# Eight more landing places for adjacency pieces, with the MLP weights landing later in the place of their low parts

## What was changed

The places in use before the ring grow from 10 to 14 for the first block (`adj_last`, over the room of `w1l` and `w1h`), and pieces 16 to 19 of the second block get places there as well, two in `adj_more` and two in `adj_last`. The weight chunks are no longer loaded into `xrows` but straight into the room of `w1l` and `w2l`, all eight of fc1 after the fourteenth piece has been made into bytes, those of fc2 one a slot in the second block. All splits move to the slots 0 to 13 of the second block; the fc1 bias products on TensorE move from slots 5 to 12 of the first block to its slots 8 to 15. The table work (`uv_rows`, `parts`) of the first block is spread over more slots.

```diff
-    EARLY = 10
+    EARLY = 14
+    STOCK = 20
...
+    W1_ORDER = (0, 2, 4, 6, 1, 3, 5, 7)
+    SPLIT_AT = ((0,), (2,), (4,), (6,), (1,), (3,), (8,), (5, 9), (7, 10), (11,), (12,), (13,), (14,), (15,))
...
+            adj_last = staged.enter_context(nc.sbuf_tensor("adj_last", [P, 4, 2048], I32))
...
+            w2_raw = raw.enter_context(nc.sbuf_tensor("w2_raw", [P, HC, D], F32))
+            w1_raw = raw.enter_context(nc.sbuf_tensor("w1_raw", [P, KC, HID], F32))
...
+        def adj_at(q):
+
+            if q < 6:
+                return uv_words[:, 2048 * q:2048 * q + 2048]
+            if q < 10:
+                return adj_more[:, q - 6, :]
+            if q < 14:
+                return adj_last[:, (q - 8) % 4, :]
+            if 16 <= q < 18:
+                return adj_more[:, q - 16, :]
+            if 18 <= q < STOCK:
+                return adj_last[:, q - 16, :]
+            return adj_ring[:, q % RING, :]
...
@@ sync engine (DMA queue)
-            sp.wait_ge(x_turned, 60)
-            for j in range(4):
-                load_w(j)
-            load_early(7)
+            for i in range(7, 12):
+                load_early(i)
             sp.wait_ge(wh_ready, NBL)
...
-            for i in range(8, EARLY):
+            for i in range(12, EARLY + RING):
                 load_early(i)
...
+            sp.wait_ge(bytes_ready, 8)
+            for q in (16, 17):
+                load_early(q)
+            sp.wait_ge(mask_step, 2)
+            load_srows(1)
+            sp.wait_ge(bytes_ready, 12)
+            for q in (18, 19):
+                load_early(q)
+            sp.wait_ge(bytes_ready, 14)
+            for c in W1_ORDER:
+                load_w(c)
+            for q in (20, 21):
+                sp.wait_ge(bytes_ready, q - 5)
+                load_piece(1, q - 16)
+            load_x(0, 0)
...
                     ahead(n, j, last)
+                    if first and j < 8:
+                        load_w(8 + j)
...
@@ ScalarE, first and second block
-                if w_chunk(0, j) is not None:
-                    split_high(w_chunk(0, j))
...
-                if w_chunk(1, j) is not None:
-                    split_high(w_chunk(1, j))
+                for c in splits(j):
+                    split_high(c)
...
@@ TensorE
             for b in range(16):
-                if 5 <= b <= 12:
-                    fc1_bias(b - 5)
-                if b == 4:
+                if b >= 8:
+                    fc1_bias(W1_ORDER[b - 8])
+                if b == 8:
                     pe.wait_ge(s_landed, 16)
...
                 if j == 8:
-                    pe.wait_ge(w_low, 8)
+                    pe.wait_ge(w_low, SPLIT_ORDER.index(6) + 1)
                 if j == 9:
                     pe.wait_ge(c1_ready, 1)
-                    pe.wait_ge(w_low, 16)
+                if j >= 9:
+                    pe.wait_ge(w_low, SPLIT_ORDER.index(j - 1) + 1)
                 slot(1, j, halves=1)
```

More of the change, by code:

```diff
@@ L83, in gat_layer @@
     EARLY_TURN = {8: 0, 13: 1}
-    EARLY_SIGNS = {10: 0, 11: 1, 13: 2, 14: 3}
+    EARLY_SIGNS = {11: 0, 12: 1, 13: 2, 14: 3}
     BYTES = 2
@@ L87, in gat_layer, with splits @@
     CR = 4
-    def w_chunk(n, j):
-        return {(0, j): j - 4 for j in range(4, 16)}.get((n, j), {(1, j): 11 + j for j in range(1, 5)}.get((n, j)))
+    W1_ORDER = (0, 2, 4, 6, 1, 3, 5, 7)
+    SPLIT_AT = ((0,), (2,), (4,), (6,), (1,), (3,), (8,), (5, 9), (7, 10), (11,), (12,), (13,), (14,), (15,))
+    SPLIT_ORDER = [c for at in SPLIT_AT for c in at]
+    def splits(j):
+        return SPLIT_AT[j] if 0 <= j < len(SPLIT_AT) else ()
     def act_chunks(n, b):
@@ L112, in gat_layer @@
             whs = prep.enter_context(nc.sbuf_tensor("whs", [P, NT, F], F32))
-            adj_more = prep.enter_context(nc.sbuf_tensor("adj_more", [P, EARLY - 6, 2048], I32))
+            adj_more = prep.enter_context(nc.sbuf_tensor("adj_more", [P, 4, 2048], I32))
             xT = prep.enter_context(nc.sbuf_tensor("xT", [P, 4, 512], F32))
             fcs = prep.enter_context(nc.sbuf_tensor("fcs", [P, D], F32))
+        with ExitStack() as staged:
+            staged.enter_context(nc.sbuf_tensor("below_staged", [P, 12288], F32))
+            adj_last = staged.enter_context(nc.sbuf_tensor("adj_last", [P, 4, 2048], I32))
+        with ExitStack() as raw:
+            raw.enter_context(nc.sbuf_tensor("below_raw", [P, 8192], F32))
+            w2_raw = raw.enter_context(nc.sbuf_tensor("w2_raw", [P, HC, D], F32))
+            w1_raw = raw.enter_context(nc.sbuf_tensor("w1_raw", [P, KC, HID], F32))
         h2 = sb("h2", [P, 2, 2, KC, 256], F32R)
@@ L119, in gat_layer @@
         w1l = sb("w1l", [P, KC, HID], F32R)
+        w1h = sb("w1h", [P, KC, HID], F32R)
         uv = sb("uv", [P, NT, 2 * PART], BF16)
-        w1h = sb("w1h", [P, KC, HID], F32R)
         fch = sb("fch", [P, D], F32R)
@@ L170, in gat_layer, with w_of, adj_landed @@
         uv_words = uv[:].rearrange("p t c -> p (t c)").bitcast(I32)
-        def adj_early(i):
-            return uv_words[:, 2048 * i:2048 * i + 2048] if i < 6 else adj_more[:, i - 6, :]
+        def w_of(j):
+            return w1_raw[:, j // 2, 512 * (j % 2):512 * (j % 2) + 512] if j < 8 else w2_raw[:, j - 8, :]
+        def adj_at(q):
[10 more added lines that the diff above has]
+            return adj_ring[:, q % RING, :]
+        def adj_landed(q):
+            if q >= STOCK or EARLY <= q < EARLY + RING:
+                return piece_landed[q % RING], 64 * (1 if q < STOCK else (q - STOCK) // RING + 2)
+            return early_landed[q if q < EARLY else q - RING], 64
         wx = m_f[:, :, :].rearrange("p a b -> p (a b)")[:, 0:KC * 66].rearrange("p (c f) -> p c f", c=KC)
@@ L229, in gat_layer @@
         out_biased = sem("out_biased")
-        early_landed = [sem(f"early_landed{i}") for i in range(EARLY)]
+        early_landed = [sem(f"early_landed{i}") for i in range(STOCK - RING)]
         first_s_stored = sem("first_s_stored")
@@ L258, in gat_layer @@
         x_landed = sem("x_landed")
-        w_landed = [sem(f"w_landed{i}") for i in range(4)]
+        w_landed = [sem(f"w_landed{i}") for i in range(16)]
         w_high = sem("w_high")
@@ L281, in adj_quarters, with load_early @@
                     yield q, adj[bass.ds(n * 512 + (i % SUB) * P, P), col:col + 512].rearrange("(g r) c -> r g c", r=Q)
[L283 to L287, removed]
             def load_piece(n, i, quarters=(0, 1)):
+                at = adj_at(16 * n + i)
                 for q, rows in adj_quarters(n, i, quarters):
-                    sp.dma_start(adj_ring[Q * q:Q * q + Q, i % RING, :].rearrange("r (g c) -> r g c", g=4), rows)\
-                      .then_inc(piece_landed[i % RING], 16)
+                    sp.dma_start(at[Q * q:Q * q + Q, :].rearrange("r (g c) -> r g c", g=4), rows)\
+                      .then_inc(adj_landed(16 * n + i)[0], 16)
+            def load_early(q):
+                load_piece(q // 16, q % 16, (0, 2, 1, 3))
             def load_srows(n):
@@ L303, in s_rows_of, with load_w, load_x @@
                     s_tab[Q * q:Q * q + Q, 4 * b0:4 * b1].rearrange("p (b k) -> p b k", k=4)
+            def load_w(j):
+                src = fc1_wT[P * (j // 2):P * (j // 2) + P, 512 * (j % 2):512 * (j % 2) + 512] if j < 8 \
+                    else fc2_wT[P * (j - 8):P * (j - 8) + P, :]
+                sp.dma_start(w_of(j), src).then_inc(w_landed[j], 16)
+            def load_x(m, p):
+                sp.dma_start(xnext[:, :, :],
+                             x[bass.ds(m * 512 + p * 256, 256), :].rearrange("(t p) d -> p t d", p=P))\
+                  .then_inc(x_landed, 16)
             sp.dma_start(cst[:], columns).then_inc(const_landed, 16)
@@ L339, in _ @@
                 sp.dma_start(*s_rows_of(q, 0 if q else 4, 16)).then_inc(s_stored, 16)
-            for i in range(8, EARLY):
+            for i in range(12, EARLY + RING):
                 load_early(i)
-            for i in range(EARLY, EARLY + RING):
-                load_piece(0, i, (0, 2, 1, 3))
             sp.wait_ge(s_stored, 64)
             sp.dma_start(snat, s_dram.rearrange("a (t p) -> (a t) p", p=P)).then_inc(s_landed, 16)
[L347 to L350, removed]
+            sp.wait_ge(bytes_ready, 8)
[13 more added lines that the diff above has]
+            load_x(0, 0)
             def store(m, p):
@@ L356, in ahead @@
             def ahead(n, j, last=False):
-                if not (last and j >= 8 or n == 0 and j + 8 < EARLY + RING):
+                if not (last and j >= 8 or 16 * n + j + 8 < STOCK + RING):
                     due = 16 * n + (j + 9 - RING)
@@ L361, in ahead @@
                     load_piece(n + (j + 8) // 16, (j + 8) % 16)
-                if j == 4 and not last:
+                if j == 4 and n and not last:
                     made = 32 * n + 2
@@ L366, in ahead @@
                     load_srows(n + 1)
[L369 to L378, removed]
+            for j in range(14, 16):
                 ahead(0, j)
```

(65 more changed lines are left out.)

## The program it belongs to

```python
h = _layernorm(x, ln1_g, ln1_b)
Wh = h @ W                                   # 8192 x 64
f_src = Wh @ a[:F_OUT, 0]
f_dst = Wh @ a[F_OUT:, 0]
e = f_src[:, None] + f_dst[None, :]
e = jnp.where(e >= 0, e, ALPHA * e)
att = jax.nn.softmax(jnp.where(adj > 0, e, MASK_VAL), axis=1)   # adj: 8192 x 8192 int32
x = x + (att @ Wh) @ fc_w.T + fc_b
h2 = _layernorm(x, ln2_g, ln2_b)
m = jax.nn.gelu(h2 @ fc1_w.T + fc1_b, approximate=False)
return x + m @ fc2_w.T + fc2_b
```

## The kernel as it stood

| | before |
|---|---|
| time, median of 3 | 1689.84 us (1688.09 to 1692.94) |
| profiled execution: time, span | 1691.95 us, 1690.0 us |
| TensorE busy | 1630.7 us, 96% |
| VectorE busy | 1259.2 us, 75% |
| ScalarE busy | 1189.7 us, 70% |
| HBM read | 311.41 MB |
| mean rate of all DMA | 196 GB/s |

### One profiled run, no edit

The page is one execution under the profiler, slowest core; times in us unless marked ns, Lnnn a source line. Parts: engine busy times, 40 slices in busy tenths (PEclk is TensorE's granted clock), DMA queues, the critical chain, the costliest instruction groups (busy, mean ns, idle before and its releaser), DMA issues.

```text
span 1690.0 us, 34508 instructions
## 1 busy us (share of the span) xinstructions
PE 1630.7 (96%) x14153; PEld 1503.2 (89%) x14153; DVE 1259.2 (75%) x2383; ACT 1189.7 (70%) x1517; POOL 69.8 (4%) x169
## 2 busy tenths in 40 slices
PE   9986779999999999999999999999999999999988
PEld 9976769999999999999999999999999999999977
DVE  7689778778777878677777778777787778786642
ACT  3569777777786777777777777777777767777322
POOL 1110000000000000000000000000000000000000
PEclk9998889999999999999999999999999999999999
DMA  9997998988888888998888888988888888888010
GB/s 233 239 228 182 263 244 205 213 202 201 207 207 209 204 199 198 213 209 204 205 204 202 211 208 190 214 201 214 202 201 206 205 214 195 204 197 198 26 38 26
DMA packets 175501, 330.49 MB, mean 196 GB/s; under 512 B 21168, under 2 KB 21360, under 8 KB 173296
## 3 DMA queue, kind: packets, MB, share of 16 engines
q1 hardware_dynamic: 104688, 198.24, 47.8%
q10 hardware_dynamic: 70656, 130.06, 34.1%
HBM read 311.41 MB, written 16.81 MB: 194 GB/s over the span
## 4 chain that ended last, share of the span: by engine, by line
PE 88%; DMA 5%; DVE 3%; ACT 3%; issue 1%; SPq 0%; ACTq 0%; POOL 0%; DVEq 0%
PE acc L758 19%; PE acc L760 19%; PE turn L802 7%; PE turn L804 7%; PE turn L803 7%; PE rowp L815 7%; PE rowp L814 7%; PE rowp L813 7%; DMA adj_ring<-in_adj 3%; PE rowp L701 2%; PE turn L791 2%; PE turn L683 1%; DMA work<-in_x 1%; ACT byte_ring L562 1%; PE turn L781 1%; DMA f_src_rows<-sd_tab 1%
## 5 line engine op out<-in xcount | busy, mean ns | idle before, releaser
L758 PE MATMUL acc<-uv,edges 128*128 128x195 bf16 x4096 | 742.2, 251 | 16.5 <-DVE edges L1039 10.2
L760 PE MATMUL acc<-uv,signs 128*128 128x195 bf16 x4096 | 740.1, 251 | 0.0
L562 ACT ACTIVATE byte_ring<-adj_ring 128x2048 int8<-128x2048 int32 x246 | 467.0, 1899 | 42.3 <-DVE edges L1013 21.7
L758 PEld LDWEIGHTS acc<-uv,edges 128*128 128x128 fp8e4 x4096 | 407.7, 100 | 80.7 <-issue 60.5
L572 ACT ACTIVATE signs<-srows,sd_tab 128x512 int8<-128x512 f32 x549 | 433.2, 868 | 20.6 <-PE acc L760 20.6
L760 PEld LDWEIGHTS acc<-uv,signs 128*128 128x128 fp8e4 x4096 | 406.1, 99 | 1.0
L604 ACT ACTIVATE m_f<-turn,c 128x256 f32<-128x256 f32 x256 | 121.1, 473 | 361.6 <-PE turn L804 361.6
L802 PE MATMUL turn<-h,w1h 128*128 128x256 f32 x1024 | 302.3, 295 | 0.6 <-DVE h L1135 0.6
L804 PE MATMUL turn<-h,w1l 128*128 128x256 f32 x1024 | 288.7, 282 | 0.0
L803 PE MATMUL turn<-h,w1h 128*128 128x256 f32 x1024 | 288.6, 282 | 0.0
L1140 DVE TENSOR_TENSOR m_l<-m_f,m_h 128x256 fp32r<-128x256 f32 x256 | 107.8, 421 | 182.1 <-ACT m_h L605 182.1
(11 more groups left out here) (124 smaller groups left out, 1490.9 us busy)
## 6 DMA issues: line engine op xcount, KB each, us to landing
adj_ring<-in_adj SPq DMA_DIRECT2D x496, 256.0 KB, 4.1
adj_ring<-in_adj ACTq DMA_DIRECT2D x488, 256.0 KB, 5.2
xnext<-in_x SPq DMA_DIRECT2D x32, 512.0 KB, 7.0
out_rows<-xrows SPq DMA_DIRECT2D x32, 512.0 KB, 6.2
adj_ring<-in_x SPq DMA_DIRECT2D x28, 256.0 KB, 12.3
uv<-in_adj SPq DMA_DIRECT2D x24, 256.0 KB, 14.2
srows<-f_src_rows SPq DMA_DIRECT2D x16, 256.0 KB, 6.3
adj_more<-in_adj SPq DMA_DIRECT2D x16, 256.0 KB, 11.8
```

Source lines behind the costliest of these rows:

```text
L562: act.activation(byte_ring[:, at, :].bitcast(I8), adj_ring[:, slot, :], ACT.Sign, scale=-1.0, bias=0.5)\
L758: pe.matmul(acc[:, s, 0:PART], eb[:, (b // 4) % 2, b % 4, P * s:P * s + P, k], uv[:, c, 0:PART], start=(c == 0), stop=(c == NT - 1), skip_ ...
L760: mm = pe.matmul(acc[:, s, PART:2 * PART], sbm[:, b % CR, P * s:P * s + P, k], uv[:, c, PART:2 * PART], start=False, stop=(c == NT - 1), s ...
```

## A guess before measuring

Transfers were taken to bound the kernel from 160 to 240 us. Idle transfer time filled (9 - 5 = 4 us), some 3 us of easier first block and 1 to 2 us of TensorE clock gave about 8 us: 1682 us, 1671 to 1690.

## Measured

The edit hardly moved the run time (+0.32%).

| | before | after |
|---|---|---|
| time, median of 10 | 1690.24 us | 1695.59 us (1693.32 to 1700.28) |
| ratio | 1 | 1.0032, 95% interval 1.0022 to 1.0043 |
| span of the profiled execution | 1690.0 us | 1694.5 us |
| mean rate of all DMA, 100 to 260 us | 228 GB/s | 219 GB/s |

The kernel became slower by 0.32%, where a gain of about 8 us was forecast; the measured time lies above the forecast range. Both kernels move 330.49 MB.

What follows compares the result with a forecast made beforehand.

Steps and rivals of the forecast that it cites:

- The transfers bound the kernel from 160 to 240 us: From about 160 to 240 us: DMA engines full, share 1.01 with 268 GB/s, TensorE busy 15.5 of 20 us.
- The change fills the transfer time that was idle from 120 to 160 us: From 120 to 160 us: eight more places let the queue use 9.2 us of transfer time thrown away.
- The weights another 2 us behind the fourteenth sign pass: First block, weight loads: a 2 us gap in the transfers, part of the 5 us taken off the 9 us filled.
- The sum of the gain: Up to 240 us: 4 us of filled transfer time, some 3 us of easier first block, 1 to 2 us of TensorE clock.
- An easier first block, for some 3 us: First block: splits leave ScalarE and VectorE, the latter its limit until 160 us, for some 3 us.
- ScalarE and the moved splits allow no more than about 8 us: ScalarE needs 3.6 us a slot, plus the moved splits in the second block, which caps the gain at about 8 us.
- The other outcome: First block, ninth step: TensorE stalls some 10 us for fc1 weights, not won back, 1697 us; slower had chance 0.07.

## Review

### Why the prediction was wrong

**The main cause.** The change made TensorE wait 23.9 us, in the middle of the first block, for the first fc1 weight chunk. TensorE runs its instructions in order, and stood from 147.8 us on. The chunk's place was free only after the fourteenth piece had been made into bytes, at 152.95 us (5.2 us of the wait); the chunk was issued at 154.93 us (2.0 us) behind 4 MB of stocked adjacency pieces and landed 16.7 us later. With the same change and the bias products that read the chunk moved to the second block, the kernel took 1682.95 us, 0.54% (0.42 to 0.67) below the kernel before instead of 0.32% above it. With the products left in place and the wait shortened to 10.5 us (the fc1 chunks issued before the last two stocked pieces) or 12.4 us (issued on the other queue) it took 1686.48 and 1685.94 us, 0.31% and 0.34% below. So the part of the wait beyond ten to twelve microseconds cost most of the loss. Whether the rest cost anything is not settled: the traced executions of these three kernels end the second block within 0.3 us of each other (277.65 to 277.94 us), the medians of the last two lie some 3 us above the first's.

**"The transfers bound the kernel from 160 to 240 us": right for the kernel before.** The chain of waits went there through the landing of ring pieces. In the kernel after it does so only from 202 us on; before that it goes through the landing of the weight chunk, until 171.67 us, and then through TensorE's and ScalarE's work.

**"The change fills the transfer time that was idle from 120 to 160 us": right from 140 to 160 us, but it does not bring time by itself.** There the DMA share rose from 0.65 to 1.07. But a wait of TensorE also holds the places of ScalarE's sign chunks, and ScalarE frees the landing places: it stood for 20.3 us. When it went on, it had the stocked pieces to work through first, and the queue was idle for 11.8 us from 180 to 200 us, against the 7.0 us that had been filled. That idle time is not the measure of the loss either: with the wait shortened to 10.5 us the queue was still idle for 10.0 us in this stretch, and the time fell by some 0.6% all the same.

**"The weights another 2 us behind the fourteenth sign pass": the step that failed.** The sum of the gain counted 2 us for the weights, as a gap in the transfers, and nothing for TensorE's wait on them. The 2 us were right for the issue (152.95 to 154.93 us). But the sum took issue for landing, 16.7 us apart, and counted the delay as a gap in the transfers alone, not as a wait of the engine that needs the data: that was 23.9 us. The DMA engines were full in those 16.7 us, share 1.06 to 1.07, so a view of DMA idle time shows nothing wrong there; the transfers stand idle only from about 190 us on.

The Trainium skill, in "DMA: Bandwidth & Descriptors", section "Queues, rings and completion order", says that each DMA engine takes a queue's descriptors in the order of its ring and turns between the queues it has work for, packet by packet. The measurements fit that: 16.7 us with 4 MB issued ahead on the same queue, 6.9 us with 2 MB less, and 8.6 us on the other queue, where the chunk does not stand behind the pieces in one ring but shares the engines with them (DMA share 1.07).

**"An easier first block, for some 3 us": the direction was right, the size far off.** The forecast gave 3 us to the splits leaving ScalarE and VectorE. The kernel before had besides a wait of the same kind as the new one, 11.2 us of TensorE in the fifth step of the first block for the table of row scores, a 32 KB load issued behind adjacency pieces, which took 13.7 us to land. The change moved that table to the ninth step, and from 120 to 140 us TensorE did 132 matmuls instead of 88. The forecast did not see it. Without the new wait the first block ended at 182.8 us instead of 197.7, some 15 us earlier, of which 7.4 us were left at the end of the second block (277.9 instead of 285.3 us). No run separates the table's move from the splits' and the products'.

**"ScalarE and the moved splits allow no more than about 8 us": neither shown nor refuted.** With the splits all in the second block and the bias products late the kernel gained 0.54% (0.42 to 0.67), 7 to 11 us. So without the wait the gain comes out near the 8 us of the forecast, but that ScalarE set it is not shown: it was busy 12.1 of 20 us from 180 to 200 us there.

**The other outcome was named and given too small a chance.** The forecast's own way to a slower kernel was this wait, priced at some 10 us that aren't won back, with an end at 1697 us, at a chance of 0.07. That the end came out near (1695.59 us) is luck: the wait was 23.9 us, more than twice the price, and most of it was made up for elsewhere, in the easier first block and in slack behind the wait. The step at which TensorE reads the chunk, the pass that frees its place and the 4 MB issued ahead of it can all be read in the program; with them the chance should have been far higher.

**What stays open.** Cutting the stock back to the first block, with the bias products late, cost 2.6 us with overlapping intervals, so what the four places for the second block are worth is not settled. Nor is what the last ten to twelve microseconds of the wait cost, nor what part of the chunk's 8.6 us on the other queue is sharing with the pieces in flight and what part the landing itself.

### What to carry to other kernels

When a queue is given room to run ahead, everything issued behind the stock arrives later by about the stock's own transfer time (here 4 MB at 239 GB/s give 17.5 us, and 16.7 us were measured). List each small load behind the stock, find the instruction that reads it on an in-order engine, and compare that instruction's time with the issue plus the time for the bytes ahead. If it is short, move the consumer later first (here worth 0.86% of the time), or issue the load before the last of the stock. Filled transfer time shows no gain by itself: here the DMA share was 1.07 while the engine that frees the landing places stood still. And a wait costs only what exceeds the slack behind it, so shortening it may be worth nearly as much as removing it (here 0.63% and 0.86%).

### What the runs showed of the hardware

A 256 KB load took 16.7 us to land behind 4 MB on its queue and 6.9 us with 2 MB less ahead of it. The issue itself slowed too: the eight issues of the fc1 chunks took 3.67 us with 2 MB less ahead, and 8.97 us behind the 4 MB, so the issuing queue's timeline alone shows the jam. A second queue passed only part of it: 8.6 us.
